# Two-step top-p graph attention: products of the passage spread over the first step, and thresholds of the second step found tile by tile

### Which function is being tuned?

```python
def _top_p_attention(X, W1, W2, W3):
    q = X @ W1.T @ W2.T
    k = X @ W3.T
    probs = jax.nn.softmax(q @ k.T / TAU, axis=-1)
    idx = jnp.argsort(-probs, axis=-1)
    sp = jnp.take_along_axis(probs, idx, axis=-1)
    cs = jnp.cumsum(sp, axis=-1)
    keep_sorted = cs - sp < TOP_P          # 0.9
    mask = jnp.zeros(probs.shape, dtype=bool).at[rows, idx].set(keep_sorted)
    A = probs * mask
    return A / jnp.maximum(A.sum(-1, keepdims=True), 1e-12)

for n in range(2):
    A = _top_p_attention(Xa, W1, W2, W3)
    Xf = R @ Xf
    Xa = A @ Xa
    Z = Z + Xf @ U1[n].T + Xa @ U2[n].T
h = X + Z                                  # then a layer norm with ln_g, ln_b
```

### What does the change do?

The first round of adjacency products is cut into units: three tiles, seven times one tile, three times two tiles (`WT`, in PSUM banks `WU`). The first eight units, ten tiles, are issued within the groups of the first step, one after each group's first transposes, and VectorE adds each to `hacc` in that group. The three units of two tiles stay in the passage. The split (`less_w`, `take_part`) is issued whole before the second step's second group. The products for `qq` are partly moved behind the first logits of either step, the copies of the passage are laced into the last group's transposes, the first exponential goes ahead of a copy, and a small `Exp` is put at ScalarE's beginning. In the second step a tile's two tries (`below` with 0 and 1) follow one another for a tile, and GpSimd's order and the semaphore counts follow.

```diff
-        QB = ((0, 1, 2, 3), (0, 4, 5, 6))
+        QB = ((0, 4, 5, 6), (0, 4, 5, 6))
...
-        RB = (4, 7)
+        WT = [(0, 1, 2)] + [(2 + g,) for g in range(1, NG)] + [(10, 11), (12, 13), (14, 15)]
+        WU = [4] * NG + [4, 7, 4]
...
                 for g in range(NG):
                     for s in range(G):
                         after_first(g, s)
-                    for s in range(G):
                         after_second(g, s)
...
-                def take_w(g):
-
-                    dve.wait_ge(rx_done, g + 1)
+                def take_w(u):
+
+                    dve.wait_ge(rx_done, u + 1)
                     dve.wait_ge(ab_part, 2 * NC)
-                    for s in range(G):
-                        t = g * G + s
-                        nc.vector.scalar_tensor_tensor(out=hacc[:, t, :], in0=bank[:, RB[g % 2], s * P:(s + 1) * P],
+                    for i, t in enumerate(WT[u]):
+                        nc.vector.scalar_tensor_tensor(out=hacc[:, t, :], in0=bank[:, WU[u], i * P:(i + 1) * P],
...
-                    if n and g == 0:
-                        take_w(7)
+                    if n == 0:
+                        if g == 0:
+                            dve.wait_ge(c_id, NT + 1)
+                        take_w(g)
...
             def _(act):
 
+                nc.scalar.activation(cum[:, 0, 0:1], ones[:, 0:1], ACT.Exp)
...
+                exp(0, 0, 0)
                 take_ab(0)
-                exp(0, 0, 0)
...
                 for p in range(2, NC):
                     take_u(p)
+                below(0, 0, 1)
                 below(0, 1, 0)
-                below(0, 0, 1)
+                exp(1, 1, 0)
                 below(0, 1, 1)
-                for g in range(NG + 1):
+                below(1, 0, 0)
+                exp(1, 1, 1)
+                take_part(0, 0)
+                below(1, 0, 1)
+                take_part(0, 1)
+                take_part(0, 2)
+                below(1, 1, 0)
+                take_part(1, 0)
+                below(1, 1, 1)
+                take_part(1, 1)
+                take_part(1, 2)
+                for g in range(1, NG + 1):
                     if g + 1 < NG:
                         exp(1, g + 1, 0)
-                    if g == 1:
-                        take_part(1, 0)
-                    if g:
-                        for k in range(4 * G):
-                            copy_MT(1, g - 1, k)
-                            if g == 1 and k == 1:
-                                take_part(1, 1)
-                                take_part(1, 2)
+                    for k in range(4 * G):
+                        copy_MT(1, g - 1, k)
                     if g + 1 < NG:
                         below(g + 1, 0, 0)
                         exp(1, g + 1, 1)
+                        below(g + 1, 0, 1)
                         below(g + 1, 1, 0)
-                        below(g + 1, 0, 1)
                         below(g + 1, 1, 1)
-                    if g == 0:
-                        for j in range(3):
-                            take_part(0, j)
...
+                def rx_tile(b, i, t):
+                    for jt in range(NT):
+                        for k in range(3):
+                            mm = nc.tensor.matmul(bank[:, b, i * P:(i + 1) * P], adjT[:, jt, t * P:(t + 1) * P],
+                                                  parts[:, k, jt, :], start=(jt == 0 and k == 0),
+                                                  stop=(jt == NT - 1 and k == 2))
+                    return mm
+
+                def rx_first(u):
+
+                    if u == 0:
+                        pe.wait_ge(c_id, NT + 1)
+                        pe.wait_ge(ab_fin, NC)
+                    elif u < NG:
+                        pe.wait_ge(w_done, WT[u][0])
...
+                    for i, t in enumerate(WT[u]):
+                        mm = rx_tile(WU[u], i, t)
+                    mm.then_inc(rx_done, 1)
...
                 logits(0, 0, 0, ready0)
+                for c in range(1, NC):
+                    make_qq(0, c)
...
-                for g in range(NG + 1):
+                for g in range(NG):
                     if g:
                         turn_mk(0, g - 1, range(2))
+                        rx_first(g)
                     if g + 1 < NG:
                         logits(0, g + 1, 1)
+                    if g == 0:
+                        rx_first(0)
                     if g:
                         turn_mk(0, g - 1, range(2, 8))
...
+                turn_mk(0, NG - 1, range(2))
+                for c in range(3):
+                    pe.wait_ge(c_xT_a, 2 + c + 1)
+                    make_kk(1, c)
+                    turn_mk(0, NG - 1, range(2 * c + 2, 2 * c + 4))
+                pe.wait_ge(c_kk_a, 2 + 1)
+                make_qq(1, 0)
...
                 logits(1, 0, 0, ready1)
+                for c in range(2, NC):
+                    make_qq(1, c)
                 for p in range(2):
                     u_quad(p)
-                rx(0, 0)
                 logits(1, 0, 1)
                 for p in range(2, NC):
                     u_quad(p)
-                rx(0, 1)
                 logits(1, 1, 0)
-                rx(0, 2)
...
+                rx_first(NG)
+                rx_first(NG + 1)
+                logits(1, 1, 1)
+                rx_first(NG + 2)
+                for j in range(3):
+                    less_w(0, j)
+                logits(1, 2, 0)
+                for j in range(3):
+                    less_w(1, j)
+                flag_sum(NG)
...
-                    if g == 0:
-                        for k in range(3, 6):
-                            rx(0, k)
...
-                    if g == 0:
-                        for k in range(6, NG):
-                            rx(0, k)
-                        for j in range(3):
-                            less_w(0, j)
...
```

More of the change, by code:

```diff
@@ L1145, in after_first @@
                     b = g % 2
-                    pool.wait_ge(tried, 4 * g + s + 1)
+                    pool.wait_ge(tried, 4 * g + 2 * s + 1)
                     nc.gpsimd.tensor_scalar(B(B_Y, s), B(B_S1, s), float(N), 0.5 * 2.0 ** FIRST, ALU.add, ALU.mult)
@@ L1161, in after_second @@
                 def after_second(g, s):
-                    pool.wait_ge(tried, 4 * g + 2 + s + 1)
+                    pool.wait_ge(tried, 4 * g + 2 * s + 2)
                     nc.gpsimd.tensor_scalar(B(B_C, s), B(B_S2, s), float(N), 0.5, ALU.add, ALU.mult)
@@ L1224, in _ @@
                 op(nc.vector.reciprocal(rinv[:, :], rinv[:, :]))
+                take_qq(0, 0)
                 take_kk(0, 1)
-                take_qq(0, 0)
                 take_kk(0, 3)
-                take_qq(0, 2)
                 def flat_parts(j, q):
@@ L1323, in add_rx @@
                 def add_rx(g):
-                    dve.wait_ge(rx_done, NG + g + 1)
+                    dve.wait_ge(rx_done, len(WT) + g + 1)
                     if PV_FIRST[g]:
@@ L1365, in group @@
                         for s in range(G):
-                            dve.wait_ge(found, 4 * g + 2 + s + 1)
+                            dve.wait_ge(found, 4 * g + 2 * s + 2)
                             if s:
@@ L1377, in group @@
                             if g == 0:
-                                take_w(3 + s)
+                                take_w(NG + 1 + s)
                         op(nc.vector.scalar_tensor_tensor(out=S(FH), in0=Z[:, b, :], scalar=1.0 - TOP_P, in1=S(Q_),
@@ L1486, in _ @@
                 row_max(0, 0, 0)
+                take_qq(0, 2)
                 rest(0)
@@ L1526, in _ @@
                     xa_quad(p)
-                take_w(1)
                 row_max(n, 1, 0)
-                take_w(2)
+                take_w(NG)
                 dve.wait_ge(u_dve, NC)
@@ L1667, in _ @@
                 take_kk(0, 0)
+                take_kk(0, 2)
                 take_qq(0, 1)
-                take_kk(0, 2)
                 take_qq(0, 3)
@@ L1686, in below @@
                     if k:
-                        act.wait_ge(found, 4 * g + s + 1)
+                        act.wait_ge(found, 4 * g + 2 * s + 1)
                         t = bt[:, B_T2, s:s + 1]
@@ L1690, in below @@
                         if g:
-                            act.wait_ge(found, 4 * (g - 1) + 2 + s + 1)
+                            act.wait_ge(found, 4 * (g - 1) + 2 * s + 2)
                         t = first[:, 0:1]
@@ L1724, in take_part @@
                     if half == 0 and j == 0:
-                        act.wait_ge(rx_done, NG)
+                        act.wait_ge(rx_done, len(WT))
                     for i in range(2):
@@ L1748, in _ @@
                         exp(0, g + 1, 0)
+                    if g == NG:
+                        for c in range(3):
+                            take_xT(1, c)
                     if g:
@@ L1751, in _ @@
                             copy_MT(0, g - 1, k)
+                            if g == NG and k in (1, 3, 5):
```

(80 more changed lines are left out.)

4 lines of the change are left out of this document (removed).

### Where does the old version spend its time?

The page is one execution under the profiler, slowest core; times in us unless marked ns, Lnnn a source line. Parts: engine busy times, 40 slices in busy tenths (PEclk is TensorE's granted clock), DMA queues, the critical chain, the costliest instruction groups (busy, mean ns, idle before and its releaser), DMA issues.

```text
span 960.4 us, 15347 instructions
## 1 busy us (share of the span) xinstructions
PE 727.0 (76%) x5091; PEld 533.5 (56%) x5091; DVE 670.6 (70%) x2313; ACT 478.4 (50%) x705; POOL 215.2 (22%) x477
## 2 busy tenths in 40 slices
PE   4999998789896183888988899964887887355274
PEld 2455554368785041566766688542765865355153
DVE  6767777524443647787782239589999999996868
ACT  5868765124443044354545278392774865811141
POOL 3403032415565050000000024020413314310000
PEclk9999999679999597799999999995987978777588
DMA  9743000446663400000000000000000000201001
GB/s 163 120 75 64 9 24 15 121 138 202 197 198 121 111 1 0 1 1 1 1 1 1 1 1 3 1 1 0 2 2 1 2 2 6 83 1 29 0 1 44
DMA packets 50438, 41.92 MB, mean 44 GB/s; under 512 B 7377, under 2 KB 48209, under 8 KB 50353
## 3 DMA queue, kind: packets, MB, share of 16 engines
q1 hardware_dynamic: 33136, 21.00, 7.9%
q0 software_dynamic: 11456, 14.62, 7.3%
q10 hardware_dynamic: 5760, 5.27, 2.1%
HBM read 39.69 MB, written 9.57 MB: 51 GB/s over the span
## 4 chain that ended last, share of the span: by engine, by line
DVE 32%; PE 22%; ACT 6%; issue 3%; DVEq 1%; SPq 0%; DMA 0%; ACTq 0%
PE bank L1867 6%; DVE big L1452 5%; PE bank L1956 5%; PE bank L1890 3%; DVE rm L1251 3%; DVE cand L1374 3%; PE bank L1939 3%; ACT big L1679 3%; DVE hacc L1369 2%; DVE big L1441 2%; DVE big L1438 2%; DVE cand L1394 2%; DVE top L1389 1%; DVE cand L1257 1%; ACT big L1706 1%
## 5 line engine op out<-in xcount | busy, mean ns | idle before, releaser
L1939 PE MATMUL bank<-ident,big 128*128 128x128 f32 x512 | 84.7, 317 | 34.7 <-DVEq L1480 28.4
L1867 PE MATMUL bank<-kk,qq 64*128 64x512 f32 x256 | 80.5, 757 | 38.6 <-ACT big L1679 38.6
L1706 ACT ACTIVATE big<-bank 128x512 f32<-128x512 f32 x128 | 71.0, 596 | 75.2 <-PE bank L1939 74.6
L1939 PEld LDWEIGHTS bank<-ident,big 128*128 128x128 f32 x512 | 65.1, 161 | 64.2 <-DVEq L1480 29.8
L1679 ACT ACTIVATE big<-bank,negm 128x2048 f32<-128x2048 f32 x32 | 62.7, 1958 | 60.0 <-DVE fsc L1484 45.9
L1890 PEld LDWEIGHTS bank<-parts,adjT 128*128 128x128 bf16 x1536 | 86.6, 98 | 2.4 <-issue 1.5
L1890 PE MATMUL bank<-parts,adjT 128*128 128x128 bf16 x1536 | 87.9, 219 | 0.0
L1147 POOL TENSOR_SCALAR bt<-bt 128x1 f32<-128x1 f32 x16 | 4.9, 306 | 365.1 <-ACT big L1696 216.6
L1452 DVE SCALAR_TENSOR_TENSOR big<-big,st 128x2048 f32<-128x2048 f32 x32 | 73.9, 2347 | 15.5 <-PE bank L1939 15.5
L365 POOL DMA_INDIRECT ys_scratch<-big,parts x62 | 59.9, 966 | 62.7 <-ACT big L720 47.0
L794 PE MATMUL bank<-big,xn 128*128 128x512 f32 x128 | 62.2, 609 | 5.7 <-DVE big L512 5.7
(11 more groups left out here) (348 smaller groups left out, 1502.9 us busy)
## 6 DMA issues: line engine op xcount, KB each, us to landing
big<-in_L_ffn_w_dram SPq DMA_DIRECT2D x93, 128.0 KB
big<-in_adj_dram POOLq DMA_DIRECT2D x8, 512.0 KB, 7.5
big<-xs_scratch ACTq DMA_DIRECT2D x31, 132.0 KB
kk<-in_adj_dram POOLq DMA_DIRECT2D x4, 512.0 KB, 8.2
qq<-in_adj_dram POOLq DMA_DIRECT2D x4, 512.0 KB, 10.0
big<-ys_scratch SPq DMA_DIRECT2D x8, 256.0 KB, 5.1
xs_scratch<-hacc SPq DMA_DIRECT2D x9, 132.0 KB
xs_scratch<-hacc ACTq DMA_DIRECT2D x8, 132.0 KB
```

The lines of the kernel that those rows point to most:

```text
L1706: nc.scalar.activation(MT[:, 4 * q:4 * q + 4, s * P:(s + 1) * P], bank[:, 5 + q % 2, :].rearrange("p (j i) -> p j i", j=4), ACT.Copy).then ...
L1867: nc.tensor.matmul(bank[:, c, :], qq[lo:lo + DA, (g * G + s) * P:(g * G + s + 1) * P], kk[lo:lo + DA, c * CH:(c + 1) * CH], start=True, st ...
L1939: mm = nc.tensor.transpose(bank[:, 5 + q % 2, j * P:(j + 1) * P], mk[:, s, jt * P:(jt + 1) * P], ident[:, :])
```

### How long did it take before?

| | |
|---|---|
| time, median of 3 | 962.48 us (961.3 to 970.3) |
| the profiled execution's own time | 962.14 us |
| its span in the profile | 960.4 us |
| mean granted TensorE clock | 0.881 |
| TensorE busy | 727.0 us (76%) |
| VectorE busy | 670.6 us (70%) |
| ScalarE busy | 478.4 us (50%) |
| GpSimd busy | 215.2 us (22%) |

### What did the forecast say?

The prediction took the passage between the steps to be bound by TensorE. Its terms summed as 962.5 - 20 - 6 - 2 + 7 = 941.5 us, stated as 940 us, range 925 to 951.

### Did it help?

New time over old: 0.9845, so faster.

Over ten runs of each, the median went from 965.88 us to 950.52 us: ratio 0.9845, 95% interval 0.9819 to 0.987, or 15 us. The profiled execution after took 951.15 us with a span of 949.4 us, 11 us less than the span shown ahead, which came from one of the quicker executions of the kernel before. The page after: span, busy time of each engine, and busy tenths in slices of 23.7 us.

What follows compares the result with a forecast made beforehand.

Steps and rivals of the forecast that it cites:

- the next limits: In the passage, the thresholds, VectorE's first group and the split come to bound next, so 20 of 27 us count.
- ten tiles leave the passage, 20 us: Passage between the steps: ten of sixteen adjacency tiles leave TensorE's chain, 27 us on TensorE, of which 20 us counted.
- What the first step pays: First step: one tile of 2.7 us added in each of seven groups, about 1 us a group staying, 7 us in all.
- less 2 for the clock: First step: the first unit of three tiles costs nothing where TensorE is little busy and keeps the clock up, saving 2 us.
- Starts of both steps: Each step's start: qq products behind the first logits, laced copies and the earlier exponential save 6 us together.
- Thresholds tile by tile: Second step's groups: finding thresholds tile by tile gives nothing, since VectorE is fed in time either way.
- The feared wait: Second tries wait for GpSimd, so VectorE waits some 4 us in seven groups; part of a 981 us case, slower chance 0.03.

### Why was the prediction near, and where its sum failed?

The prediction was 940 us with a range of 925 to 951. Measured were 950.5 us against 965.9, 1.6% faster, where the forecast was 2.3% of the 962.5 us then known. The time lies just inside the slow end of the range; the way and the next limits were right, and the largest term was too large.

**The main cause.** The passage between the steps, from the second step's first row maximum to its second group, fell from 84.3 to 69.9 us, and the first step paid 7.5 us for it. The passage became shorter by two things together: ten of sixteen adjacency tiles left it, and ScalarE's exponentials and the split of the result into bf16 parts were issued earlier and whole. Taking either back took back the gain. With the tiles moved but exponentials and split in their old places the kernel took 0.9982 of the time before; with these issued early but all tiles in the passage, 0.9990; with neither, and the rest of the change kept, 0.9966; with both, 0.9845. TensorE's share shows why: before, it was busy 76.94 of 84.20 us of the passage, which leaves at most 7.3 us for any order of ScalarE's work to gain. With ten tiles gone and the old places it was busy 58.05 of 81.50 us, so something else was last.

One thing limits this. In the two runs with exponentials and split in their old places a tile's two threshold tries still followed one another, and ScalarE stood for GpSimd's answer between them, 4.18 and 2.63 us with the tiles moved, 2.53 and 2.61 us with the tiles back; in the kernel before, where the two tiles' tries take turns, it did not stand there at all. With the tiles back and exponentials and split in their old places the passage took 88.5 us against 84.3 in the kernel before, so this order is worse than that of before. That the tiles would gain nothing in the whole order of before is therefore not shown. The run with the early order and all tiles has a burden of its own: ScalarE stood 20.13 us for the split's first products, with tries queued behind it. The windows over the passage, of the kernel before, of the one with tiles moved and exponentials and split in their old places, and of the changed one (length, then busy us of PE, PEld, DVE, ACT, POOL, clock, DMA):

```profile
542.40:626.60 84.20, 76.94 (x921) 61.74 (x922) 49.12 (x132) 51.63 (x60) 16.85 (x76) 0.98 0.01 2
```

```profile
546.50:628.00 81.50, 58.05 (x443) 36.14 (x446) 46.48 (x123) 51.49 (x60) 20.63 (x76) 0.83 0.00 1
```

```profile
544.70:614.60 69.90, 52.03 (x429) 33.66 (x430) 46.52 (x123) 48.52 (x56) 17.95 (x76) 0.93 0.00 1
```

**The step that failed: "ten tiles leave the passage, 20 us".** The sum took 27 us off TensorE and cut it to 20 for whatever would come next. The whole passage gave 14.4 us, and the tiles alone gave less: with the exponentials and the split in their old places the moved tiles shortened the passage by 7.0 us (88.5 to 81.5) and lengthened the first step by 4.6. I had put the gain down to the tiles and held the reordering of ScalarE's queue for a detail, while it is what lets the freed time be used.

**What came to bound next, as forecast.** The prediction named the thresholds, VectorE's first group and the split as the next limits. In the changed kernel VectorE stands 8.8 us still at the end of the first group, for a flags' sum that TensorE issues behind the split. With two of the split's three rounds left out the passage fell by a further 8.8 us, to 61.1, and the time to 0.9772. The passage's gain would then have been 23.2 us, near the 27 that the ten tiles take on TensorE.

**A queue runs in order.** With the tiles moved and the exponentials in their old places, an exponential whose row maximum began at 562.16 us started at 577.11 us, behind three tries, one of which stood 4.18 us for GpSimd's answer. The Trainium skill, in "PSUM — Partial Sum Buffer", section "Engine vs sequencer instructions", calls the queues of ScalarE, VectorE and GpSimd strict FIFO; the trace agrees with these 15 us.

**What the first step pays: 7 us forecast, less 2 for the clock.** The first step, from its first to its last group's pass over the kept rows, grew by 7.5 us against the kernel before (129.3 to 136.8 us). Against the runs that have the tiles back in the passage (131.5 and 131.0 us) it is 5.3 and 5.9 us, since those were 2 us longer than the kernel before without any tile; so the price is 5 to 8 us. Three of the five ordinary groups pay 1.0 to 1.2 us, as forecast, because a tile of 2.84 us fills the 1.85 us in which TensorE had waited for the exponential. The other two became 0.6 and 0.5 us shorter, and there the clock paid: in the three kernels without tiles in the first step their logits took 3.65 to 3.68 and 3.02 to 3.08 us, with the tiles 1.99 in every run. So the clock brought some 1.7 us in each of two groups (an estimate: these gain 0.6 and 0.5 where the others pay 1.1), but not where the prediction had it, in the first. The unit of three tiles kept it at 1.00 to 380 us, but then TensorE was idle for 5 us and the granted clock of the stretch from 388 us was 0.60, and the next single tile ran in it:

```profile
388.00:396.00 8.00, 6.89 (x60) 6.50 (x62) 3.81 (x28) 3.27 (x5) 0.00 (x0) 0.60 0.01 3
```

```profile
389.11 1.97 PE L1950 MATMUL bank<-ident,big 128*128 128x128 f32 x8 [5.38 <-DVEq L1476]
390.87 4.54 PE L1873 MATMUL bank<-parts,adjT 128*128 128x128 bf16 x48
```

The second group's logits did become quicker by the clock, 1.99 us instead of 3.79, but they began later by more than that, so this group is 1.6 us longer instead of 2 shorter. In the last group there is no exponential to wait for, so the tile costs its full length, and the products before it fell into a stretch at a clock of 0.62 (5.47 us where 3.84 is usual); that group alone is 3.8 us longer.

**Starts of both steps: 6 us forecast, 5.5 measured.** From the first step's last pass to the second step's first row maximum it is 4.0 us less in every kernel that has the laced copies and later qq products. From the layer norm before the first step (331.50 us before, 331.79 after) to the first step's first pass it is 1.45 us less. The function table of the exponential had been loaded there between the first row maximum and the exponential, 1.28 us:

```profile
351.59 1.28 ACT L1678 ACT_TABLE_LOAD   x1
```

After, it is loaded at 328.38 us, while ScalarE has nothing to do. No run parts this from the later qq products and the exponential's new place. The Trainium skill, in "ScalarE: Activation LUTs", section "What ACT_TABLE_LOAD costs", has about 1283 ns for the load, which agrees, and another 1380 ns of drain, which does not show here: the exponential begins at 352.88 us, 1.29 us after the load began.

**Thresholds tile by tile: nothing forecast, nothing measured.** This holds for the second step's groups 2 to 7: with them back in the old order of tries the ratio was 0.9839, and the time from the second group to the end 0.5 us shorter. The feared wait, in which ScalarE stands for GpSimd between a tile's two tries, came: 42.9 us in 12 waits over these groups, and none in the kernel before. But ScalarE has this time to spare there (in the kernel before it stood 44.8 us for VectorE instead), and VectorE, which was to lose 4 us a group by it, waited 0.6 us for GpSimd's answers in all. Inside the passage, where ScalarE is short of time, the same order has a price: 2.2 and 1.6 us of such waits in the changed kernel, and by the trace 4.3 us of a longer passage (88.5 against 84.3) where the exponentials and the split stood in their old places with all the tiles in the passage. The prediction gave this order no term in the passage; what it costs the changed kernel there no run shows.

**What stays open.** The stretches account for 11.3 us of the median's 15.4; the two profiled executions differ by no more, and the rest lies within what the part ahead of the first step moves from one execution to another. The order is worth 11.6 us of the passage with the tiles moved (81.5 to 69.9). With the split's second half alone put back late the passage took 74.7 us, which gives 4.8 us to that half and 6.8 to the rest of the order, but the measured ratio of 0.9926 would give the half more; so the shares stay open. Up to 4.18 us of the rest may be the wait for GpSimd that the tries tile by tile brought. Not run: the tiles moved in the whole order of before, and the changed kernel with tries that take turns in the passage's two groups.

### What carries over to other kernels?

Work taken off a saturated engine pays only as far as the queues behind it are ready: after the move, follow the other engines' orders of issue and ask which of them would now be last. Here, with the rest of the change in place, moving and reordering were worth nothing each and 1.2% together, so a change that "does nothing" alone may be half of one that does. When an order is put back to test it, compare every stretch with the kernel before: here one part of the new order, the tries, stayed in, and by the trace it cost 4.3 us. Fillers go best where an engine already waits for another; in a group without such a wait, and where the clock has dropped, they cost their full price or more.

### What did the runs show of the hardware?

TensorE's granted clock fell soon after the filler ended: 1.00 with the three tiles to 380 us, 0.60 in the stretch from 388 us, behind a gap of 5.38 us in TensorE's work. What followed the filler at once ran fast, logits of 1.99 us at 380.83 us where the kernel before took 3.78; what followed the gap did not. The same 48 bf16 matmuls took 4.54 us there and 2.84 us in a stretch at 1.00.
